# Graph transformer layer: tail inputs loaded during the attention, normalisation in two groups of tiles, centring two tiles ahead

## The edit

The loads of `ao_w`, its bias, the normed residual `x2` and the three small vectors move from the start of the tail to the end of the attention's transfer program: they are issued once the last head pair has been projected, into memory that `g.nTh` and `g.nTl` no longer need (the tail's buffers take the same addresses). Variance, square root and reciprocal are done in two groups of five tiles, the first after tile 5 (scaled after tile 7). Tiles 0 and 1 are centred before the projections end, tile 0 is turned before the last projection, and in the loop the centring is two tiles ahead, not one.

```diff
--- before.py
+++ after.py
@@ -1797,6 +1797,9 @@
                     sp.wait_ge(k_mm, m)
                     sp.dma_start(qw[:], strided_view(g.ffn_q_w)[:, :, bass.ds(m * 128, 128)]).then_inc(qw_in, 16)
                     sp.dma_start(kw[:], strided_view(g.ffn_k_w)[:, :, bass.ds(m * 128, 128)]).then_inc(kw_in, 16)
+                sp.wait_ge(q_mm, MP)
+                sp.wait_ge(k_mm, MP)
+                fetch_tail_inputs(sp, g)
 
             @block.gpsimd
             def _(e):
@@ -2058,6 +2061,26 @@
 
 
 
+def tail_inputs(sb):
+
+    return [sb("x2", [T, NT, D]), sb("wo", [128, KT, D]), sb("bo", [T, D]), sb("gain", [128, KT]), sb("shift", [128, KT]),
+            sb("bu", [128, FJ])]
+
+
+def fetch_tail_inputs(sp, g):
+
+    x2, wo, bo, gain, shift, bu = g.tail_in
+    for c in range(2):
+        ks = slice(c * KT // 2, (c + 1) * KT // 2)
+        sp.dma_start(wo[:, ks], weight_view(g.ffn_ao_w)[:, ks]).then_inc(g.tail_wo_in[c], 16)
+    for rows in (slice(0, 112), slice(112, T)):
+        sp.dma_start(x2[rows], node_view(g.y_dram)[rows]).then_inc(g.tail_y_in, 16)
+    sp.dma_start(bo[:], g.ffn_ao_b.partition_broadcast(T)).then_inc(g.tail_small_in, 16)
+    for dst, v in ((gain, g.ffn_n2_g), (shift, g.ffn_n2_b), (bu, g.ffn_up_b)):
+        sp.dma_start(dst[:], v.rearrange("(k p) -> p k", p=128), allow_slow_non_contiguous=True).then_inc(g.tail_small_in, 16)
+
+
+
 def tail(nc, g):
 
     def over_tiles(e, pair):
@@ -2067,17 +2090,18 @@
             pair(i)
         pair(NT // 2 - 1)
 
+    GROUP = (slice(0, NT // 2), slice(NT // 2, NT))
     inside = lambda n, least=0: not isinstance(n, int) or least <= n < NT
     with ExitStack() as ctx:
         sb = lambda n, s, d=F32: ctx.enter_context(nc.sbuf_tensor("ta_" + n, s, d))
         ps = lambda n, s: ctx.enter_context(nc.psum_tensor("ta_" + n, s, F32))
         sem = lambda n: g.sem("ta_" + n)
-        wo, wu, wd = sb("wo", [128, KT, D]), sb("wu", [128, KT, FF]), sb("wd", [128, FJ, D])
+        tail_inputs(sb)
+        x2, wo, bo, gain, shift, bu = g.tail_in
+        wu, wd = sb("wu", [128, KT, FF]), sb("wd", [128, FJ, D])
         woh, wol = sb("woh", [128, KT, D], F32R), sb("wol", [128, KT, D], F32R)
         wdh, wdl = sb("wdh", [128, FJ, D], F32R), sb("wdl", [128, FJ, D], F32R)
-        x2 = sb("x2", [T, NT, D])
-        bo, bd = sb("bo", [T, D]), sb("bd", [T, D])
-        gain, shift, bu = sb("gain", [128, KT]), sb("shift", [128, KT]), sb("bu", [128, FJ])
+        bd = sb("bd", [T, D])
         stats, mv = sb("stats", [T, NT, 12]), sb("mv", [T, NT, 2])
         veps, std, rstd, tmp = (sb(n, [T, NT]) for n in ("veps", "std", "rstd", "tmp"))
         sh, sl = sb("sh", [128, 2, KT, T], F32R), sb("sl", [128, 2, KT, T], F32R)
@@ -2086,8 +2110,7 @@
         uT = sb("uT", [128, 2, FJ, T])
         uh, ul = sb("uh", [128, 2, FJ, T], F32R), sb("ul", [128, 2, FJ, T], F32R)
         TR, O = ps("TR", [128, 2, 2, 512]), ps("O", [128, 2, 2, 512])
-        y_in = [sem("y_in0"), sem("y_in1")]
-        wo_in, w_in, b_in = [sem("wo_in0"), sem("wo_in1")], sem("w_in"), sem("b_in")
+        w_in, b_in = sem("w_in"), sem("b_in")
         in_, sent = [sem("in0"), sem("in1")], [sem("sent0"), sem("sent1")]
         woh_ok, wol_ok, wdh_ok, wdl_ok, uh_ok, ul_ok, lo_ok, stats_ok, started = (
             sem(n) for n in ("woh_ok", "wol_ok", "wdh_ok", "wdl_ok", "uh_ok", "ul_ok", "lo_ok", "stats_ok", "started"))
@@ -2101,19 +2124,9 @@
         with nc.Block() as block:
             @block.sync
             def _(sp):
-                for c in range(2):
-                    ks = slice(c * KT // 2, (c + 1) * KT // 2)
-                    sp.dma_start(wo[:, ks], weight_view(g.ffn_ao_w)[:, ks]).then_inc(wo_in[c], 16)
-                for c in range(2):
-                    ts = slice(c * NT // 2, (c + 1) * NT // 2)
-                    sp.dma_start(x2[:, ts], node_view(g.y_dram)[:, ts]).then_inc(y_in[c], 16)
-                    if c == 0:
-                        sp.dma_start(bo[:], g.ffn_ao_b.partition_broadcast(T)).then_inc(b_in, 16)
                 sp.dma_start(wd[:], weight_view(g.ffn_down_w)).then_inc(w_in, 16)
                 sp.dma_start(wu[:], weight_view(g.ffn_up_w)).then_inc(w_in, 16)
                 sp.dma_start(bd[:], g.ffn_down_b.partition_broadcast(T)).then_inc(b_in, 16)
-                for dst, v in ((gain, g.ffn_n2_g), (shift, g.ffn_n2_b), (bu, g.ffn_up_b)):
-                    sp.dma_start(dst[:], v.rearrange("(k p) -> p k", p=128), allow_slow_non_contiguous=True).then_inc(b_in, 16)
                 for p in range(2):
                     sp.dma_start(xt[:, p], g.xj[p * T:(p + 1) * T, :]).then_inc(in_[p], 16)
                 with sp.Fori(0, NT // 2 - 1) as i:
@@ -2148,30 +2161,19 @@
             @block.tensor
             def _(e):
 
-                for n in range(NT + 1):
-                    if n < NT:
-                        if n >= 2:
-                            e.wait_ge(lo_ok, n - 1)
-                        for k in range(KT):
-                            ins = e.transpose(TR[:, n % 2, k // 3, k % 3 * T:(k % 3 + 1) * T],
-                                              g.ao[:, n, k * 128:(k + 1) * 128], g.ident[0:T, 0:T])
-                        ins.then_inc(tr_mm, 1)
-                    u = n - 1
-                    if u >= 0:
-                        e.wait_ge(lo_ok, u + 1)
-                        if u >= 2:
-                            e.wait_ge(add_ok, u - 1)
-                        for k in range(KT):
-                            if u == 0:
-                                e.wait_ge(wol_ok, k + 1)
-                            for c in range(2):
-                                for x, w in ((sh, woh), (sh, wol), (sl, woh)):
-                                    ins = e.matmul(O[0:T, u % 2, c, 0:HALF], x[:, u % 2, k], w[:, k, c * HALF:(c + 1) * HALF],
-                                                   start=(k == 0 and x is sh and w is woh), stop=(k == KT - 1 and x is sl))
-                        ins.then_inc(mm, 1)
-                e.wait_ge(w_in, 32)
-                e.wait_ge(add_ok, NT)
-                e.wait_ge(wdl_ok, FJ)
+                def project(u):
+
+                    e.wait_ge(lo_ok, u + 1)
+                    if u >= 2:
+                        e.wait_ge(add_ok, u - 1)
+                    for k in range(KT):
+                        if u == 0:
+                            e.wait_ge(wol_ok, k + 1)
+                        for c in range(2):
+                            for x, w in ((sh, woh), (sh, wol), (sl, woh)):
+                                ins = e.matmul(O[0:T, u % 2, c, 0:HALF], x[:, u % 2, k], w[:, k, c * HALF:(c + 1) * HALF],
+                                               start=(k == 0 and x is sh and w is woh), stop=(k == KT - 1 and x is sl))
+                    ins.then_inc(mm, 1)
 
                 def turn(n, p):
                     e.wait_ge(z_ok, n + 1)
@@ -2207,7 +2209,20 @@
                         if inside(n - 1):
                             down(n - 1, 1 - p)
 
+                for n in range(NT):
+                    if n >= 2:
+                        e.wait_ge(lo_ok, n - 1)
+                    for k in range(KT):
+                        ins = e.transpose(TR[:, n % 2, k // 3, k % 3 * T:(k % 3 + 1) * T],
+                                          g.ao[:, n, k * 128:(k + 1) * 128], g.ident[0:T, 0:T])
+                    ins.then_inc(tr_mm, 1)
+                    if n > 0:
+                        project(n - 1)
                 turn(0, 0)
+                project(NT - 1)
+                e.wait_ge(w_in, 32)
+                e.wait_ge(add_ok, NT)
+                e.wait_ge(wdl_ok, FJ)
                 over_tiles(e, pair)
                 down(NT - 1, 1)
 
@@ -2221,16 +2236,14 @@
 
                 high(0)
                 for k in range(KT):
-                    e.wait_ge(wo_in[k // 3], 16)
+                    e.wait_ge(g.tail_wo_in[k // 3], 16)
                     e.activation(woh[:, k], wo[:, k], ACT.Copy).then_inc(woh_ok, 1)
                 for n in range(1, NT):
                     high(n)
                     if n == 3:
                         e.wait_ge(w_in, 32)
                         e.activation(wdh[:], wd[:], ACT.Copy).then_inc(wdh_ok, 1)
-                e.wait_ge(var_ok, 1)
-                e.activation(std[:], veps[:], ACT.Sqrt).then_inc(std_ok, 1)
-                e.wait_ge(b_in, 80)
+                e.wait_ge(g.tail_small_in, 64)
 
                 def affine(n, p):
                     e.wait_ge(zt_mm, n + 1)
@@ -2253,7 +2266,13 @@
                             ins = e.activation(uT[:, p, j], TR[:, 1, p, j * T:(j + 1) * T], ACT.Gelu, bias=bu[:, j:j + 1])
                         ins.then_inc(u_ok, 1)
 
+                def deviation(c):
+                    e.wait_ge(var_ok, c + 1)
+                    e.activation(std[:, GROUP[c]], veps[:, GROUP[c]], ACT.Sqrt).then_inc(std_ok, 1)
+
+                deviation(0)
                 affine(0, 0)
+                deviation(1)
```

(56 more changed lines are left out.)

## The computation

```python
def _L0_ffn_ref(x, ...):
    ...
    attn_out = jnp.einsum('bhst,bhtd->bhsd', attn, V).transpose(0, 2, 1, 3).reshape(b, s, d)
    x = x + (attn_out @ ao_w + ao_b)
    normed2 = _ln(x, n2_g, n2_b)
    ffn = jax.nn.gelu(normed2 @ up_w + up_b, approximate=False) @ down_w + down_b
    return x + ffn
...
x = x + _L0_ffn_ref(_layernorm(x, axis=-1)[None], ...)[0]
```

## The kernel as it stood

| | |
|---|---|
| time, median of 3 | 3226.94 us (3220.97 to 3230.5) |
| the profiled execution's own time | 3228.72 us |
| its span | 3227.2 us |
| TensorE busy | 2595.2 us, 80% of the span |
| VectorE busy | 1924.3 us, 60% |
| ScalarE busy | 1117.4 us, 35% |
| mean granted TensorE clock | 0.905 |
| granted clock in 2985 to 3025 us | 0.67 |

### One profiled run, no edit

One profiled execution on the slowest core, in us unless ns is written; L12 is line 12 of the kernel. 1 busy time (PEld: TensorE's weight loads), 2 busy tenths in 40 slices (PEclk: granted clock), 3 DMA queues, 4 the chain that ended last, 5 costly groups with the idle time before them and its releaser, 6 DMA issues. The chain is left out here.

```text
span 3227.2 us, 39825 instructions
## 1 busy us (share of the span) xinstructions
PE 2595.2 (80%) x14187; PEld 2235.9 (69%) x14187; DVE 1924.3 (60%) x3031; ACT 1117.4 (35%) x2133; POOL 851.9 (26%) x451
## 2 busy tenths in 40 slices
PE   2978888898696737888883897899698899889576
PEld 1757766785496736777883797444488898888576
DVE  4834444535589936989883323433387678668332
ACT  0124444420111125556662111111075567556021
POOL 2368888100054401333223000001112202210001
PEclk9989999999798968989986899899799999999788
DMA  4222222414232222222222332300100000001201
GB/s 138 96 52 11 11 11 11 78 34 156 84 106 88 71 105 90 73 73 73 79 81 82 115 110 88 118 18 15 28 19 18 18 0 18 18 0 42 85 27 59
DMA packets 179724, 193.77 MB, mean 60 GB/s; under 512 B 80400, under 2 KB 142982, under 8 KB 178377
## 3 DMA queue, kind: packets, MB, share of 16 engines
q1 hardware_dynamic: 84749, 147.29, 13.8%
q0 software_dynamic: 78944, 31.44, 5.8%
q10 hardware_dynamic: 15934, 13.88, 1.4%
HBM read 137.04 MB, written 61.31 MB: 61 GB/s over the span
## 5 line engine op out<-in xcount | busy, mean ns | idle before, releaser
L1200 PE MATMUL gr_acc<-gr_h,gr_ring 125*125 125x193 f32 x2400 | 435.3, 346 | 144.9 <-DVE gr_ring L1163 138.5
L1200 PEld LDWEIGHTS gr_acc<-gr_h,gr_ring 125*125 125x125 f32 x2400 | 423.6, 200 | 156.7 <-DVE gr_ring L1163 106.8
L1135 DVE SCALAR_TENSOR_TENSOR gr_ring<-gr_vb,as,gr_ring 125x1250 f32<-125x1250 f32 x120 | 225.7, 1882 | 67.0 <-ACT gr_ring L1101 67.0
L1974 ACT ACTIVATE at_A<-at_S,at_nmax 125x416 f32<-125x416 f32 x360 | 214.0, 611 | 66.6 <-DVE at_nmax L2013 66.6
L989 DVE CUSTOM_DVE_ANT_0 li_junk<-li_cnt,li_maskT 125x1250 f32<-125x1250 f32 x120 | 221.3, 1844 | 9.2 <-DMA li_cnt<-score_rows 5.5
L2020 DVE TENSOR_TENSOR at_pl<-at_S,at_ph 125x375 fp32r<-125x375 f32 x360 | 190.2, 583 | 60.6 <-ACT at_ph L1967 60.6
L1698 PE MATMUL ro_PR<-ro_basis,ro_stage 128*125 128x512 f32 x480 | 213.0, 594 | 0.0
L1163 DVE SCALAR_TENSOR_TENSOR gr_ring<-gr_ring,gr_cnt 125x1250 f32<-125x1250 f32 x120 | 210.8, 1757 | 0.0
L1101 ACT ACTIVATE gr_ring<-gr_ub,asad 125x1250 f32<-125x1250 f32 x120 | 160.7, 1340 | 109.5 <-PE gr_acc L1200 79.4
L2013 DVE TENSOR_REDUCE at_nmax<-at_S 125x1 f32<-125x1254 f32 x120 | 175.7, 1464 | 34.4 <-PE at_S L1873 24.9
L1119 ACT ACTIVATE gr_ring<-gr_ring 125x1250 f32<-125x1250 f32 x120 | 149.1, 1243 | 130.1 <-DVE gr_ring L1135 130.1
(11 more groups left out here) (385 smaller groups left out, 5999.9 us busy)
## 6 DMA issues: line engine op xcount, KB each, us to landing
gnn_h<-li_ho ACTq DMA_DIRECT2D x30, 375.0 KB
gr_h<-gnn_h SPq DMA_DIRECT2D x12, 937.5 KB
gnn_nodes<-gr_node POOLq DMA_DIRECT2D x12, 937.5 KB, 13.5
jo_node<-gnn_nodes SPq DMA_DIRECT2D x30, 375.0 KB
li_cnt<-score_rows SPq DMA_DIRECT2D x12, 610.4 KB
gr_ub<-score_uv SPq DMA_DIRECT2D x12, 610.4 KB
gr_vb<-score_uv SPq DMA_DIRECT2D x12, 610.4 KB
li_w<-in_L_gnn_W_dram SPq DMA_DIRECT2D x3, 2304.0 KB, 11.8
```

Source lines behind the costliest of these rows:

```text
L1135: e.scalar_tensor_tensor(out=ring[:, j % RING], in0=vb[:, j // NT], scalar=g.as02[:, j % NT, bass.ds(i * 2 + j // NT, 1)], in1=ring[:, j % ...
L1200: ins = e.matmul(acc[0:T, d // 2, d % 2 * 256:d % 2 * 256 + HC], ring[:, j % RING, tile(d)], h[:, p, s], start=(s == 0 and d % 2 == 0), st ...
L1974: e.activation(A[:, s % 2, b * CS:b * CS + n], S[0:T, s % 2, b, 0:n], ACT.Exp, bias=nmax[:, s % 2:s % 2 + 1], accum_out=part[:, s % SLOTS, ...
```

## Measured

Run time went down by 1.6%.

The changed kernel takes 3174.85 us (median of 4, 3173.65 to 3175.67) against 3225.18 us: ratio 0.9843, 95% interval 0.9826 to 0.986. It is faster by 50.3 us.

What follows compares the result with a forecast made beforehand. The prediction took the tail to be held by VectorE's wait for the last small loads, then by the normalisation, then by residual reloads. Savings of 40.6 + 10.2 = 50.8 us gave 3176 us, range 3168 to 3188.

Steps and rivals of the forecast that it cites:

- The wait of 34.9 us, 2.2 us of slow matmuls and about 3.5 us of an earlier first projection go: 40.6 us: Tail up to the end of the projections: TensorE's idle wait, slow matmuls after it and the weights' landing time go, 40.6 us.
- The attention leaves its buffers early enough: Before the tail: overwritten buffers are last read near 2875 us, some 90 us ahead, against about 56 us of loads.
- The attention might be slowed by the loads, the strongest way to a slower kernel: Last attention pair: 5 MB of loads slow it by the tail's gain, ending near 3240 us; given little chance.
- From the end of the projections to the first reload 16.5 us and not 27.3: Projections' end to first residual reload: early centring and turn save 10.8 us, less 0.6 for the moved turn: 10.2 us.
- Behind that point nothing is gained, since each tile waits for its residual input, and centring two tiles ahead doesn't touch it: Tile loop after the first reload: no gain, as each tile waits for a 9.8 us transfer issued late.

## Looking back

### Why the prediction was right

The time was forecast at 3176 us and came out at 3174.85. The main cause: in the kernel before, TensorE stood still for 34.9 us near the start of the tail, because VectorE waited for the last of eleven transfers in one queue, a small vector, before it added the first tile. In the changed kernel this wait is gone. The early loads alone, without the rest of the change, brought the kernel to 3186.1 us, 41.6 us below the old one on the same chip; the regrouped normalisation with its earlier centring brought the last 11.3, of which 9.7 show in the length of the tail.

Point by point:

- *The wait of 34.9 us, 2.2 us of slow matmuls and about 3.5 us of an earlier first projection go: 40.6 us.* Right in size: in the profiles the end of the projections comes 39.6 us sooner, counted from the start of the tail, and with the loads early and the old computing the gain was 41.6 us in all. The first projection starts 3.7 us closer to the start of the tail. There was slow matmul time at two places before, 8.2 us for the first projection of the tail and 8.5 for the first one after the idle stretch, where 6.3 is usual; now only the first of the tail has it (8.5 us). What makes the wait go was only in part what the prediction said; see below.
- *The attention leaves its buffers early enough.* Right. The loads start at 2874.3 us and are over soon after 2904, the tail begins at 2968.8. They took some 30 us. The 56 of before were for eleven transfers, of which eight moved; either fits into the 94 us between.
- *The attention might be slowed by the loads, the strongest way to a slower kernel.* It was not: TensorE is busy for 424.1 us of the 460 us ahead of 2960 in the one kernel and 424.2 in the other. The loads move 6.6 MB, not the 5 that the prediction gave them, and even so nothing there gets slower.
- *From the end of the projections to the first reload 16.5 us and not 27.3.* Measured 16.2, but the estimate was made up differently. It counted an add, one turn, two up-projections, one down-projection and a wait for the second group's square root. TensorE made two turns, and the square root held it up by only 0.2 us; a second chain, over that square root, ScalarE and GpSimd, ended 0.1 us behind TensorE's. So the closeness of 16.5 to 16.2 is partly luck. Of the 11 us gained, 6.3 hang on centring tile 1 before the projections end: with that centring put back the first reload came 22.5 us after them. Part of the gain is clock: before, TensorE idled for 6.3 us through the normalisation, its granted clock in the first up-projection was 0.63, and that took 6.2 us; now the clock stays at 1.00 there and the same matmuls take 4.2 us.
- *Behind that point nothing is gained, since each tile waits for its residual input, and centring two tiles ahead doesn't touch it.* Right, within 1.4 us of the 114.8 that follow the first reload. The period is 13.0 us with two tiles ahead and with one, and 13.2 before. Putting centring back to one tile costs 6.4 us, nearly all of it ahead of the first reload. The bound itself was shown from the other side: with the reload issued ahead of the store, the period falls to 9.3 us and the kernel to 3141.5 us, with 29 us of that inside the tail.

What the prediction did not see is why the load part is worth 41.6 us. It put that to moving the loads in time. But the change also put them into another order and cut the residual into 112 and 13 rows, and with both of these and the loads still inside the tail the kernel takes 3190.1 us, 15.2 us above the changed one. So only 15 of the 41.6 us need the early place. Loading the residual with all 125 rows in that kernel makes the tail 11.3 us longer, because a 125-row transfer moves at 129 GB/s on 0.33 of the DMA engines' time and 112 rows at 236 GB/s on all of it. The Trainium skill states a rule for this, in "DMA: Bandwidth & Descriptors", section "Why a DMA increments its semaphore by 16 and not by 1": the number of engines is the largest one up to 16 that divides the slowest dimension of both sides. That gives 5 of 16 for 125 rows, a share of 0.31, and 16 for 112, and the trace agrees with both (shares of 0.33 and 1.04). The rate grows less than the number of engines, 1.8 times and not 3.2; why stays open.

Counted from the start of the tail to the end of the projections, where the new computing adds only one turn, the 39.6 us split into three: 12.9 for the order in which the loads stand in the changed kernel (114.6 us before, 101.7 with this order and 125 rows), 11.7 for the rows (90.0 with 112 and 13), and 14.9 for the early place (75.1). Another order in the old kernel, with all small loads ahead of the residual, gave 12 to 14 us and no more: the add of the first tile moves forward by 28.5 us, and then ScalarE's wait for the down and up weights holds everything up until 3024.8 us. In the kernel before this wait ended at 3022.8 us, hidden behind VectorE's, so with these weights left where they stood, no place for the small vectors gives the whole 34.9 us.

The small vectors, 7.5 KB in all, took 20.9 us to issue in the changed kernel, though much of that was behind the residual still on its way. The Trainium skill, same page, section "Rules for kernel authors", says that a strided last dimension lowers to one descriptor per element; the trace agrees in kind, as it counts 2062 packets under 512 bytes in the old tail's first 70 us, and the three vectors have 1920 elements.

### What to carry to other kernels

A wait for the last transfer of a queue has three cures: issue earlier, put the transfers into another order, and shape each so that it runs on all engines. Here they gave 14.9, 12.9 and 11.7 us. Measure them apart, and look for the wait that stands hidden behind the one you remove: a reorder alone uncovered ScalarE's. When a loop's chain shows a reload that is issued behind a store, try swapping the two: here one swapped pair of lines shortened the tail by 29 us, more than half of what the whole change gave. And an engine's wait that is removed can also give back slow matmuls behind it, some 2 us each time here.

### What the runs showed of the hardware

- A load of 375 KB over 125 rows comes back 9.3 us after its issue behind a store of the same size, and after 6.0 us ahead of it. At the 129 GB/s of such transfers the store's bytes are 3.0 us, and the whole difference of 3.3 us is close to that. It fits that the two go one after the other over the same engines: the DMA engines' share is 0.28 to 0.30 while they run, no more than for one such transfer.
- An issue takes longer when much is on its way ahead of it in the queue. In the kernel before, one issue of `bo` took 10.48 us and one of `wd` 15.14 us on the transfer queue, behind the residual's halves; in the changed kernel the same issue of `wd`, with nothing ahead of it, took 0.37 us.
- A transfer on few engines leaves the others free: behind a 125-row residual 1078 small packets went out within 8 us while the large transfers kept their 126 GB/s, and three small vectors were issued in 11.1 us. Behind one that used all engines only one small packet went out in the last 10 us before it was through, and the issues took 20.5 us. As far as the traces show, this is why the better shape gave 11 us of tail and not the 17 expected.
- More engines don't mean as much more rate: 112 rows moved at 236 GB/s on all engines and 125 rows at 129 GB/s on a third of them.
